# A gated cross-attention block: the transposing transfer of the rows is issued earlier in SyncE's order, and one load of input rows too

**Profiler page.** The page is one execution under the profiler, slowest core; times in us unless marked ns, Lnnn a source line. Parts: engine busy times, 40 slices in busy tenths (PEclk is TensorE's granted clock), DMA queues, the critical chain, the costliest instruction groups (busy, mean ns, idle before and its releaser), DMA issues. The chain is left out here.

```text
span 395.5 us, 6516 instructions
## 1 busy us (share of the span) xinstructions
PE 332.6 (84%) x2406; PEld 158.1 (40%) x2406; DVE 266.4 (67%) x511; ACT 182.0 (46%) x352; POOL 177.4 (45%) x153
## 2 busy tenths in 40 slices
PE   0977418869799897996998899889999999999983
PEld 0544102312333332432333233344655655656652
DVE  3966727958778586585476665349888797884661
ACT  1343015645666565464464565135444344353430
POOL 6289551745887575764646434204413323120000
PEclk9998756968999898696697888899999999999998
DMA  7568571372543455245344300001140440531111
GB/s 214 148 188 197 140 190 45 81 163 83 113 122 96 103 153 119 59 133 106 87 122 89 56 2 0 2 0 30 27 108 11 96 107 0 108 80 28 54 55 56
DMA packets 60642, 35.32 MB, mean 89 GB/s; under 512 B 35832, under 2 KB 59816, under 8 KB 60608
## 3 DMA queue, kind: packets, MB, share of 16 engines
q1 hardware_dynamic: 59840, 34.46, 35.0%
q0 software_dynamic: 208, 0.15, 0.5%
q10 hardware_dynamic: 560, 0.26, 0.2%
HBM read 15.85 MB, written 11.60 MB: 69 GB/s over the span
## 5 line engine op out<-in xcount | busy, mean ns | idle before, releaser
L805 DVE TENSOR_REDUCE neg_max<-mx 128x4 f32<-128x616 f32 x128 | 97.3, 791 | 54.6 <-PE mx L922 54.3
L624 ACT ACTIVATE probs<-st_bank 128x512 f32<-128x512 f32 x160 | 89.7, 595 | 68.6 <-PE st_bank L966 65.8
L922 PE MATMUL mx<-k_stack,q_stack 49*128 49x154 f16 x512 | 46.3, 252 | 22.1 <-DVE neg_max L805 14.0
L1485 DVE SCALAR_TENSOR_TENSOR n_hidden<-n_up_bank,n_silu 128x512 f32<-128x512 f32 x48 | 32.6, 681 | 28.8 <-PE n_up_bank L1512 25.2
L1436 ACT ACTIVATE n_silu<-n_gate_bank 128x512 f32<-128x512 f32 x48 | 28.0, 595 | 51.7 <-PE n_gate_bank L1512 51.7
L1512 PE MATMUL n_gate_bank<-xt,w_gu 128*128 128x512 f16 x192 | 49.3, 379 | 1.8 <-PEq L335 1.8
L1512 PE MATMUL n_up_bank<-xt,w_gu 128*128 128x512 f16 x192 | 49.3, 379 | 0.0
L922 PEld LDWEIGHTS mx<-k_stack,q_stack 49*128 49x128 f16 x512 | 20.9, 99 | 68.5 <-issue 34.2
L997 PE MATMUL acc<-wo,att_t 128*128 128x256 f32 x112 | 43.7, 509 | 0.0
L546 POOL TENSOR_TENSOR att<-tp,inv 128x512 f32<-128x512 f32 x16 | 16.9, 1056 | 55.4 <-DVE inv L823 55.4
L966 PE MATMUL st_bank<-q_stack,k_stack 50*128 50x512 f16 x128 | 38.3, 427 | 3.1 <-ACT probs L624 2.7
(11 more groups left out here) (131 smaller groups left out, 444.1 us busy)
## 6 DMA issues: line engine op xcount, KB each, us to landing
q_stack<-q_scratch SPq DMA_DIRECT2D x32, 192.0 KB, 3.4
x_sb<-in_x_dram SPq DMA_DIRECT2D x8, 512.0 KB, 5.1
q_scratch<-q_hi SPq DMA_DIRECT2D x32, 128.0 KB
out_dram<-x_sb SPq DMA_DIRECT2D x7, 512.0 KB, 3.3
q_scratch<-q_lo SPq DMA_DIRECT2D x16, 128.0 KB
k_stack<-k_scratch SPq DMA_DIRECT2D x4, 240.0 KB, 4.6
wi_gu<-in_w_gate_t_dram SPq DMA_DIRECT2D x1, 768.0 KB, 4.6
wi_gu<-in_w_up_t_dram SPq DMA_DIRECT2D x1, 768.0 KB, 4.6
```

What stands on the lines that cost most here:

```text
L624: act.activation(probs[:, k, :], st_bank[k % 2][:, :], ACT.Exp, scale=EXP_SCALE).then_inc(exp_done, 1)
L805: dve.tensor_reduce(neg_max[:, t, :, UNIT_PAIRS * w:UNIT_PAIRS * (w + 1), tile], mx[v % 2][:, :, 0:UNIT_PAIRS * KEYS].rearrange("q r (a k) ...
L922: return pe.matmul(mx[v % 2][:, r, KEYS * a:KEYS * a + KEYS], q_stack[rows, n % 2, p, P * tile:P * tile + P], k_stack[rows, p, n // PER_BA ...
L1485: dve.scalar_tensor_tensor(hidden[:, h % 2, :], up_bank[use % FFN_BANKS][:, :], HIDDEN_SCALE * WEIGHT_SCALE / X_SCALE, silu[:, use % FFN_B ...
```

**Starting point.**

- median of three runs: 398.02 us (396.86 to 399.12)
- profiled execution: 397.47 us, span 395.5 us
- TensorE busy: 332.6 us (84%)
- VectorE busy: 266.4 us (67%)
- ScalarE busy: 182.0 us (46%)
- GpSimd busy: 177.4 us (45%)
- mean granted TensorE clock: 0.898 of full speed

**Computes.**

```python
# x: (4, 1024, 256), ctx: (4, 154, 256), 16 heads of 16, hidden 768
a = layernorm(x)
q = a @ W_Q + b_Q; k = ctx @ W_K + b_K; v = ctx @ W_V + b_V
attn = softmax(where(mask, -max, q @ k.T / sqrt(16)))      # per head
x = x + tanh(g_xattn) * ((attn @ v) @ W_O + b_O)
h = layernorm(x)
x = x + tanh(g_ffn) * ((silu(h @ wg.T) * (h @ wu.T)) @ wd.T)   # w* = int weights / 127
```

**Modification.** In the loop over the chunks SyncE issues `transpose_x(c + 3)` right behind `bounce_max(c + 1, 0)`, ahead of the weight loads and of `stack_max(c + 1, 0)`. Before, it was the last issue of a turn, behind `bounce_q(c + 2, 1)`. In the part ahead of the loop `load_x(4)` moves up, from behind `stack_q(1, 1)` to right behind `transpose_x(2)`. No other engine's program is changed.

```diff
             load_x(3)
             transpose_x(2)
+            load_x(4)
             bounce_max(0, 0)
             bounce_q(1, 0)
             stack_max(0, 0)
             stack_q(1, 0)
             bounce_q(1, 1)
             bounce_max(0, 1)
             stack_q(1, 1)
-            load_x(4)
             stack_max(0, 1)
             load_x(5)
...
                 if c + 1 < CHUNKS:
                     bounce_max(c + 1, 0)
+                if c + 3 < PREPARED:
+                    transpose_x(c + 3)
                 if c in (3, 4):
                     sp.dma_start(wi_gu[:, :, c - 3, :], rows((w_gate_t, w_up_t)[c - 3])).then_inc(weights_loaded, 16)
                 if c == 5:
                     sp.dma_start(wi_d[:], rows(w_down_t)).then_inc(weights_loaded, 16)
                 if c + 1 < CHUNKS:
                     stack_max(c + 1, 0)
                 if c + 2 < CHUNKS:
                     bounce_q(c + 2, 1)
-                if c + 3 < PREPARED:
-                    transpose_x(c + 3)
```

**Outcome.** Change in run time: -8.3%.

The changed kernel takes 368.0 us (median of four runs, 362.32 to 370.94) against 398.06 us before on the same chip: ratio 0.917, 95% interval 0.905 to 0.929. Two executions of the changed kernel, over 1.5% slower than its fastest, are left out of the ratio, which is why it is not the quotient of the medians. The profiled execution took 367.65 us, with a span of 365.6 us against 395.5 us, and a mean granted clock of 0.946 against 0.898.

What follows compares the result with a forecast made beforehand. The prediction took TensorE, held by late-arriving data where the change acts, as the bound: 398 us less 25.4 us (24.4 - 4 + 5) gives 372.6 us. It predicted 372.5 us, range 363 to 386 us.

Steps and rivals of the forecast that it cites:

- The main cause: First halves of chunks 1 to 5: issuing the transfer earlier removes TensorE's five waits; running like second halves, they save 24.4 us.
- The waits cost clock as well as time: First halves of chunks 1 to 5: 76.3 us against 51.9 us for second halves; longest, 19.2 us, at clock 0.64.
- The deduction of 4 us: Chunk starts: 4 us taken off because the transfer occupies SyncE for 2.9 us and the maxima's return queues behind it.
- The gain of 5 us from the earlier load: TensorE's 6.7 us stall behind VectorE, which awaits the fifth chunk: 5 us counted, as the load shares DMA engines.
- The way to a slower kernel: Seven chunk starts: late maxima cost 4.9 us each, 34 us against 29 us removed, about 403 us; chance of slower 0.04.
- The sum of 25.4 us: Whole kernel: total predicted gain, 24.4 - 4 + 5 us, all on the path since the feed-forward network starts when attention ends.

**Why the prediction was right, and which of its terms were off.**

- **The main cause: the rows were ready and their transfer stood behind a wait that had nothing to do with them.** The rows traced were split at 94.6 us and their transfer was issued at 103.7 us, behind SyncE's waits for the queries of the second half; in the changed kernel it starts 1.7 us after the split. The prediction held that moving the transfer removes five waits of TensorE and that the first halves of chunks 1 to 5 would then run like the second ones, for 24.4 us. They fell from 75.70 to 51.27 us, by 24.4 us. That the two agree to the tenth is luck: with exact edges the second halves before took 52.73 us, 23.0 us less than the first ones, and most of the remaining 1.5 us is chunk 1's first half, which fell to 9.14 us. With the transfer moved alone the kernel took 373.1 us against 398.5 us.
- **The waits cost clock as well as time.** The prediction read this from the longest first half, 19.2 us at a granted clock of 0.64. Shown: with the transfers left late and six matmuls run in each wait, the clock stayed at 1.00 in these halves and they took 64.01 us in the profiled execution; the median of the kernel was 386.6 us against 398.5 us. So of the 24.4 us at least 11.7 us are clock and at most 12.7 us waiting, because the added matmuls held TensorE 2.7 us longer than the waits had. The Trainium skill, "TensorE: Matmul & The Clock Gate", Part 1, says that the clock of an idle array is gated to half its rate; the trace agrees, with a granted clock of 0.50 in the 3.0 us from 130.8 us on, behind a wait of 1.97 us.
- **The deduction of 4 us for returns that queue behind the transfer was too large.** The second halves of chunks 1 to 5 lost 2.0 us, 1.7 us of it in two waits for the returning maxima, at the starts of chunks 5 and 6, where the issue of a weight load stood in front of them too, as it had before the change; chunk 4 had the same order and did not wait. With the transfer issued one place later, behind the return of the maxima, these halves took 52.68 us, as before the change (52.73 us).
- **The gain of 5 us from the earlier load had the right size by luck, for a wrong reason.** The prediction took 1.7 us off the stall of 6.7 us, in which TensorE waited behind VectorE for the load of the fifth chunk, because the load would share the DMA engines with the bounce of chunk 1's queries. No delay shows: ahead of chunk 0 TensorE waited 3.38 us for these queries, 3.35 us before. The whole stall went; the first half of chunk 0 took 12.18 us instead of 17.60 us, a gain of only 5.4 us, at a clock of 0.53. With the load moved alone, the program up to there being the same, this half ran at 0.69 and gained 7.05 us.
- **Chunks 6 and 7 gave 2.0 us that the prediction did not count.** No wait of TensorE that a transfer ended lay there before; the granted clock over the stretch was 0.87 against 0.84. No run shows that this comes of the change: the stretch took 54.9 us at 0.84 with the transfer behind the maxima's return, and 50.3 us at 0.93 with the transfer moved alone. Why its clock differs stays open.
- **The way to a slower kernel did not come about.** It had the maxima returning late at seven chunk starts, with lower clock. Two starts waited, 0.39 and 1.32 us, and the halves behind them ran at a clock of 1.00.

The sum of 25.4 us was 4.5 us short of the 29.9 us between the two profiled spans: 2.0 us from the deduction, 0.4 us from the load, 2.0 us from chunks 6 and 7. Each of these is read from one execution of each kernel, and the changed kernel alone took from 362.3 us, at a mean clock of 0.959, to 370.9 us, at 0.937.

**What to carry to other kernels.**

In a queue that issues in a fixed order, compare for each transfer the time at which its source is ready with the time of its issue; a gap of 9.1 us with a consumer waiting at the other end is time to be had by reordering alone. Price a TensorE wait by the length of the whole half that holds it beside a half without it, not by the wait: here 12.7 us of waits cost 24.4 us. Of the places ahead of the unrelated wait, the two that were tried did the same: ahead of the short return of the maxima and just behind it, the kernel took 368.0 and 367.6 us.

**What the runs showed that was not expected.**

Waits of nearly the same length cost very different amounts. Before the change the first halves of chunks 2, 3 and 4 waited 2.01, 1.97 and 2.04 us for the rows and took 12.01, 13.37 and 16.45 us, at mean clocks of 1.00, 0.87 and 0.69. With only the load moved, chunk 2's half took 15.09 us at 0.77 after a wait of 2.03 us. This makes the clock's share uncertain from one half to the next. And TensorE work whose result is thrown away paid: 7.3 us of added matmuls in a kernel whose rows came no earlier than before made it 12 us faster.
